# Attention scores and value products on TensorE tiles of 64 rows by 32 columns, with the value product split over two PSUM banks

## The edit

Scores, group scores and value products all use tiles of 64 rows by 32 columns. A score matmul is cut into four by keys, a group score matmul into four by queries. The value product of a step becomes eight matmuls: rows 0 to 63 of the keys add up in bank 6, rows 64 to 127 in bank 7, for every head. VectorE copies bank 6 and adds bank 7 to the copy, so that the next head's value product waits for that sum instead of for the division two heads back. The four transposes of a head go to bank 5, in steps 12 to 15; the group scores of the following head wait for the division that reads that bank. In the last head the output projection of the first batch begins two steps later, after the division of the head before.

```diff
--- before.py
+++ after.py
@@ -43,6 +43,7 @@
 CHUNKS = B * BC
 CT = CB * P
 KT = D // P
+QUARTERS = P // 32
 PARTS = 2
 HALF = P // 2
 SHIFT_AT = HALF - 1
@@ -61,7 +62,7 @@
 LOADS = 6
 G_FIRST = 3
 PAIRS = KB // 2
-TURNS_AT = (2, 12, 13, 14)
+TURNS_AT = (12, 13, 14, 15)
 X1_POOL = 2
 OUT_POOL = 7
 OUT_ROOT = 10
@@ -172,8 +173,8 @@
         s_half, s_gsum, s_vhead, s_gps, s_gmax, s_shT, s_shrow = map(
             sem, ("s_half", "s_gsum", "s_vhead", "s_gps", "s_gmax", "s_shT", "s_shrow"))
         s_shift = [sem(f"s_shift{n}") for n in range(2)]
-        s_scores, s_exp, s_pv, s_oT, s_otr, s_rden, s_out = map(
-            sem, ("s_scores", "s_exp", "s_pv", "s_oT", "s_otr", "s_rden", "s_out"))
+        s_scores, s_exp, s_pv, s_o0, s_oT, s_otr, s_rden, s_out = map(
+            sem, ("s_scores", "s_exp", "s_pv", "s_o0", "s_oT", "s_otr", "s_rden", "s_out"))
 
         e_token, e_tr, e_trc, e_wo, e_woc, e_ss = map(sem, ("e_token", "e_tr", "e_trc", "e_wo", "e_woc", "e_ss"))
         e_bn0, e_clip, e_bn, e_norm, e_x1, e_bn1 = map(sem, ("e_bn0", "e_clip", "e_bn", "e_norm", "e_x1", "e_bn1"))
@@ -905,12 +906,14 @@
 
             def copy_out(g, m):
                 dve.wait_ge(s_pv, g * KB + KB)
-                nc.vector.tensor_copy(oT[:, m % 2, :], ps[:, 6 + m % 2, :]).then_inc(s_oT, 1)
-
-            def divide(g, m):
+                nc.vector.tensor_copy(oT[:, m % 2, :], ps[:, 6, :]).then_inc(s_o0, 1)
+                dve.wait_ge(s_o0, g + 1)
+                nc.vector.tensor_tensor(oT[:, m % 2, :], oT[:, m % 2, :], ps[:, 7, :], ALU.add).then_inc(s_oT, 1)
+
+            def divide(g, m, bank=5):
 
                 dve.wait_ge(s_otr, (g + 1) * CB)
-                tokens = ps[:, 6 + m % 2, :].rearrange("p (j c i) -> p j c i", j=CB, c=QC)
+                tokens = ps[:, bank, :].rearrange("p (j c i) -> p j c i", j=CB, c=QC)
                 nc.vector.reciprocal(rden[:, m % 2, :, :], tokens[:, :, :, DH:DH + 1].rearrange("p j c o -> p j (c o)")
                                      ).then_inc(s_rden, 1)
                 dve.wait_ge(s_rden, g + 1)
@@ -943,8 +946,8 @@
 
 
             copy_out(HEADS - 2, 0)
+            divide(HEADS - 2, 0)
             turned(0)
-            divide(HEADS - 2, 0)
             for c in range(BC):
                 if c > 0:
                     turned(c)
@@ -956,7 +959,7 @@
             exp_map(0)
             clip_rows(0, BC)
             copy_out(HEADS - 1, 1)
-            divide(HEADS - 1, 1)
+            divide(HEADS - 1, 1, 7)
 
 
             def out_norm(b):
@@ -1182,8 +1185,11 @@
 
                 f, q0 = j // CB % 2, j // (2 * CB) * CT + j % CB * P
                 rows = slice(f * HALF, f * HALF + SHIFT_AT)
-                return nc.tensor.matmul(ps[:, bank, :], qT[m % 3][rows, q0:q0 + P], group_sums[rows, :],
-                                        start=True, stop=True)
+                for c in range(QUARTERS):
+                    last = nc.tensor.matmul(ps[c * VW:(c + 1) * VW, bank, :],
+                                            qT[m % 3][rows, q0 + c * VW:q0 + (c + 1) * VW], group_sums[rows, :],
+                                            start=True, stop=True)
+                return last
 
             def first_scores(n):
 
@@ -1197,6 +1203,7 @@
                 if pair == 0:
                     pe.wait_ge(s_gsum, g + 1)
                     pe.wait_ge(s_shrow, g)
+                    after(pe, s_out, g - 2)
                 pe.wait_ge(s_gmax, groups_of(g) + pair)
                 for f in range(2):
                     last = group_product(m, BLOCK_ORDER[2 * pair + f], 4 + f)
@@ -1247,8 +1254,10 @@
                 after(pe, s_exp, g * (2 * KB) + (kb * 2 + half - 1))
                 for n in range(2):
                     rows = slice(n * HALF, (n + 1) * HALF)
-                    last = nc.tensor.matmul(ps[:, half * 2 + n, :], kT[m % 3][rows, kb * P:(kb + 1) * P],
-                                            qT[m % 3][rows, half * CT:(half + 1) * CT], start=True, stop=True)
+                    for c in range(QUARTERS):
+                        k0 = kb * P + c * VW
+                        last = nc.tensor.matmul(ps[c * VW:(c + 1) * VW, half * 2 + n, :], kT[m % 3][rows, k0:k0 + VW],
+                                                qT[m % 3][rows, half * CT:(half + 1) * CT], start=True, stop=True)
                 last.then_inc(s_scores, 1)
 
             def weigh(g, m, kb):
@@ -1256,18 +1265,21 @@
                 pe.wait_ge(s_exp, g * (2 * KB) + (kb * 2 + 2))
                 if kb == 0:
                     pe.wait_ge(s_vhead, g + 1)
-                    after(pe, s_out, g - 1)
-
-                for c in range(QC):
-                    last = nc.tensor.matmul(ps[c * VW:(c + 1) * VW, 6 + m % 2, :], v_head[:, m % 2, kb, :],
-                                            probs[:, (m * KB + kb) % RING, c * CT:(c + 1) * CT], start=(kb == 0), stop=(kb == KB - 1))
+                    after(pe, s_oT, g)
+
+                for n in range(2):
+                    rows = slice(n * HALF, (n + 1) * HALF)
+                    for c in range(QC):
+                        last = nc.tensor.matmul(ps[c * VW:(c + 1) * VW, 6 + n, :], v_head[rows, m % 2, kb, :],
+                                                probs[rows, (m * KB + kb) % RING, c * CT:(c + 1) * CT],
+                                                start=(kb == 0), stop=(kb == KB - 1))
                 last.then_inc(s_pv, 1)
 
-            def turn_out(g, m, some=range(CB)):
+            def turn_out(g, m, bank, some=range(CB)):
 
                 pe.wait_ge(s_oT, g + 1)
                 for j in some:
-                    nc.tensor.transpose(ps[:, 6 + m % 2, j * P:(j + 1) * P],
+                    nc.tensor.transpose(ps[:, bank, j * P:(j + 1) * P],
                                         oT[:, m % 2, j * P:(j + 1) * P], ident_sb[:, :]).then_inc(s_otr, 1)
 
             def turn_attention(c):
@@ -1303,16 +1315,18 @@
                     elif not first:
                         weigh(g - 1, m - 1, KB - 1)
                     if kb == 1 and last:
-                        turn_out(g - 1, m - 1)
+                        turn_out(g - 1, m - 1, 5)
                     if kb in TURNS_AT and not first and not last:
-                        turn_out(g - 1, m - 1, (TURNS_AT.index(kb),))
+                        turn_out(g - 1, m - 1, 5, (TURNS_AT.index(kb),))
                     if kb == G_FIRST + PAIRS and not last:
                         turn_max(g + 1, m + 1, 4)
-                    if last and kb < 2 * BC:
+                    if last and kb == 2:
+                        pe.wait_ge(s_out, HEADS - 1)
+                    if last and 2 <= kb < 2 * BC + 2:
                         if kb % 2 == 0:
-                            turn_attention(kb // 2)
+                            turn_attention(kb // 2 - 1)
                         else:
-                            out_product(kb // 2, 4)
+                            out_product(kb // 2 - 1, 4)
 
             pe.wait_ge(s_memset, 9)
             pe.wait_ge(s_clipped, 4 * CHUNKS)
@@ -1324,7 +1338,7 @@
                     pe.wait_ge(s_memset, 11)
                 head(g, g, g == 0, g == HEADS - 1, loads_of(g + 1))
             weigh(HEADS - 1, HEADS - 1, KB - 1)
-            turn_out(HEADS - 1, HEADS - 1)
+            turn_out(HEADS - 1, HEADS - 1, 7)
 
             def turn_tokens(c):
```

## The program it belongs to

```python
sc = (-jnp.einsum('bhqi,bhki->bhqk', q[..., :1], k[..., :1])
      + jnp.einsum('bhqc,bhkc->bhqk', q[..., 1:], k[..., 1:])) / dh ** 0.5
at = jax.nn.softmax(sc, axis=-1)
out = jnp.einsum('bhqk,bhkc->bhqc', at, vv)
out = jnp.transpose(out, (0, 2, 1, 3)).reshape(B, T, d)
return _project(_exp_map(mu, out @ Wo.T))
```

## The kernel as it stood

| | |
|---|---|
| time, median of 3 runs | 1343.61 us (1341.55 to 1344.13) |
| the profiled execution: time, span | 1342.83 us, 1341.0 us |
| TensorE matmuls busy | 1212.6 us, 90% |
| TensorE weight loads busy | 376.4 us, 28% |
| ScalarE busy | 1147.6 us, 86% |
| VectorE busy | 650.5 us, 49% |
| GpSimd busy | 124.7 us, 9% |
| mean granted TensorE clock | 0.98 |

### Profiler output for the unedited kernel

How to read it: one execution, slowest core, us unless ns; L and a number is a source line. 1 busy time by engine, 2 the same in 40 slices (tenths; PEclk the granted TensorE clock), 3 DMA queues, 4 the chain that set the end, 5 groups by cost and what they waited for, 6 DMA issues and landing times.

```text
span 1341.0 us, 20323 instructions
## 1 busy us (share of the span) xinstructions
PE 1212.6 (90%) x7776; PEld 376.4 (28%) x7776; DVE 650.5 (49%) x1148; ACT 1147.6 (86%) x1390; POOL 124.7 (9%) x138
## 2 busy tenths in 40 slices
PE   0998989999999999999999999999999999878894
PEld 0543412222222222222222222222222223446563
DVE  6663433433444444334334444443343344598987
ACT  3564489999999999999999999999999998647572
POOL 2233310000000000000000000000000010130113
PEclk9998989999999999999999999999999999989998
DMA  5223210011000000000101000000101100000003
GB/s 182 53 72 100 65 33 25 24 34 30 30 26 24 24 24 24 24 24 24 34 30 30 27 24 24 24 24 24 25 24 34 31 7 1 1 0 1 1 16 110
DMA packets 33192, 44.90 MB, mean 33 GB/s; under 512 B 6727, under 2 KB 25031, under 8 KB 33095
## 3 DMA queue, kind: packets, MB, share of 16 engines
q1 hardware_dynamic: 33095, 43.61, 11.0%
HBM read 30.87 MB, written 12.58 MB: 32 GB/s over the span
## 4 chain that ended last, share of the span: by engine, by line
ACT 33%; issue 26%; PE 25%; DVE 13%; POOL 1%; SPq 1%; DMA 1%; ACTq 0%; DVEq 0%; POOLq 0%
ACT work L555 30%; PE ps L1262 9%; PE ps L1250 6%; PE ps L1151 3%; PE ps L1144 3%; DVE stats L671 3%; PE ps L1270 2%; DVE work L1037 1%; DVE v_sb L998 1%; DVE y_sb L998 1%; DVE y_sb L715 1%; DVE v_sb L900 1%; PE ps L1137 1%; DMA k_parts<-parts 1%; PE ps L1171 1%
## 5 line engine op out<-in xcount | busy, mean ns | idle before, releaser
L555 ACT ACTIVATE work<-ps 128x1024 f32<-128x1024 f32 x1024 | 969.6, 1022 | 32.3 <-PE ps L1250 23.9
L1262 PE MATMUL ps<-work,v_head 128*32 128x512 f32 x4096 | 547.6, 607 | 0.1
L807 DVE TENSOR_REDUCE group_max<-ps 128x2 f32<-128x1024 f32 x248 | 304.1, 1226 | 265.3 <-PE ps L1185 265.3
L1250 PE MATMUL ps<-q_two,k_two 64*128 64x512 f16 x1408 | 274.2, 389 | 29.8 <-ACT work L555 20.7
L1250 PEld LDWEIGHTS ps<-q_two,k_two 64*128 64x128 f16 x1408 | 67.3, 93 | 361.6 <-ACT work L555 316.5
L1250 PE MATMUL ps<-parts 64*128 64x512 f16 x640 | 124.6, 386 | 9.2 <-ACT work L555 6.5
L1262 PEld LDWEIGHTS ps<-work,v_head 128*32 128x32 f32 x4096 | 80.7, 108 | 123.8 <-issue 122.8
L335 POOL TENSOR_TENSOR v_head<-v_sb,one_col 128x256 f32<-128x256 f32 x32 | 19.5, 612 | 901.8 <-PE ps L1262 901.8
L914 DVE RECIPROCAL rden<-ps 128x16 f32<-128x16 f32 x32 | 8.2, 258 | 172.2 <-PE ps L1270 172.2
L1185 PE MATMUL ps<-group_sums,q_two 63*128 63x512 f16 x352 | 70.6, 379 | 7.2 <-DMA q_two<-q_parts 5.4
L1250 PEld LDWEIGHTS ps<-parts 64*128 64x128 f16 x640 | 30.9, 92 | 159.6 <-ACT work L555 140.9
(11 more groups left out here) (148 smaller groups left out, 949.9 us busy)
## 6 DMA issues: line engine op xcount, KB each, us to landing
k_two<-k_parts SPq DMA_DIRECT2D x44, 128.0 KB
x_sb<-in_x SPq DMA_DIRECT2D x8, 512.0 KB, 8.3
out<-y_sb SPq DMA_DIRECT2D x8, 512.0 KB, 2.9
q_parts<-parts SPq DMA_DIRECT2D x16, 240.0 KB, 2.4
k_parts<-parts SPq DMA_DIRECT2D x16, 240.0 KB, 2.4
k_two<-k_parts SPq DMA_DIRECT2D x44, 64.0 KB
q_two<-q_parts SPq DMA_DIRECT2D x44, 64.0 KB
k_two<-k_parts SPq DMA_DIRECT2D x44, 60.0 KB
```

The lines of the kernel that those rows point to most:

```text
L555: nc.scalar.activation(probs[:, (m * KB + kb) % RING, half * 2 * CT:(half + 1) * 2 * CT].rearrange("p (a q) -> p a q", a=2), ps[:, half * ...
L807: nc.vector.tensor_reduce(group_max[:, m % 2, j:j + CB + 1:CB], ps[:, 4:6, :], AX_X, ALU.max).then_inc(s_gmax, 1)
L1250: last = nc.tensor.matmul(ps[:, half * 2 + n, :], kT[m % 3][rows, kb * P:(kb + 1) * P], qT[m % 3][rows, half * CT:(half + 1) * CT], start= ...
L1262: last = nc.tensor.matmul(ps[c * VW:(c + 1) * VW, 6 + m % 2, :], v_head[:, m % 2, kb, :], probs[:, (m * KB + kb) % RING, c * CT:(c + 1) * ...
```

## Timing with the edit

Change in run time: +0.32%.

The changed kernel takes 1347.11 us (median of 8 runs, 1345.72 to 1348.86) against 1343.05 us before: a ratio of 1.0032, 95% interval 1.0021 to 1.0043. It is slower by 4.1 us; 10 us gained were forecast. The time lies inside the forecast range, on the other side of before.

The account below looks back on a forecast made before the run. ScalarE's exps were taken as the floor, with TensorE nearly full. 14 us won in the middle and 6 us at the ends, less 8 and 2, gave 10 us gained: 1334 us, between 1313 and 1370 us.

Parts of the forecast that it names:

- the wait: Head starts: value product waits for copy and addition; TensorE stands some 0.6 us, charged 0.25 us, 8 us over 31 heads.
- the two ends: First and last head, where TensorE has more to do: 6 us of the 18 us left there would be won.
- the middle: Middle of the heads: 4.29 us in 300, or 14 us over about 1000 us of heads, can be won.
- The bound was ScalarE: While the heads run: ScalarE's two exps, 1.9 us, are the floor; TensorE's step of 1.84 us falls below.
- Equal tiles let the engine overlap its seams: Between TensorE's scores and value products: three seams a step, about 0.15 us each, may overlap with one tile shape.
- More matmuls cost nothing: TensorE's steps: twelve instructions become 32, issued side by side; the opposite case, 0.1 us more a step, gives 1370 us.
- The later projection in the last head: Last head: the output projection, begun later, costs 2 us.

## Looking back

### Why the prediction was wrong

The change is slower by 4.1 us (1347.11 against 1343.05 us) because two large effects on the 32 heads cancel and the last head loses 3.8 us. The largest single cost, and the main cause that the gain never showed, is the wait for VectorE's copy and addition at the head of every head: with the addition left out the changed kernel took 1327.88 us, 19.2 us less, or 0.62 us for each of 31 heads. Against it stands a gain of about the same size, 17.9 us in the heads, that came with the equal tiles. Beside the forecast, the wait was 11 us dearer, the two ends came out nearly 8 us worse, and the middle gave 4 us more.

The account, from the two traces. "Heads" runs from the first exp to the copy of head 30, "last head" from there to the last copy:

| stretch | before | after | difference |
|---|---|---|---|
| heads | 956.76 us | 957.60 us | +0.84 |
| last head | 50.06 us | 53.13 us | +3.07 |
| last copy to last division | 1.71 us | 2.44 us | +0.73 |
| all else (start and end) | 332.47 us | 332.23 us | -0.24 |
| span | 1341.0 us | 1345.4 us | +4.40 |

Point by point:

- *The bound was ScalarE, at 1.9 us for two exps, with TensorE close behind.* Right for the changed kernel, only half right for the one before. After the change TensorE waits for ScalarE in ordinary steps (0.35 us in a step late in the last head), and steps that also hold group scores take 1.83 us each instead of 1.83 and 1.91 in turn. The exps of these steps, first in the changed kernel, then in the one before:

```profile
L556 ACT ACTIVATE work<-ps x17: 1018/1117/1142, 612.6 to 627.2; 128x1024 f32<-128x1024 f32 x17
```

```profile
L555 ACT ACTIVATE work<-ps x16: 1018/1023/1045, 614.4 to 628.4; 128x1024 f32<-128x1024 f32 x16
```

  The view gives the shortest, median and longest exp in ns and the first and last start. With their scores ready, exps start 0.91 us apart (17 starts in 14.6 us). In the kernel before they start 0.93 to 0.94 us apart in the same steps (16 starts in 14.0 us), though ScalarE's records leave no gap there; two exps keep step with TensorE's 1.83 and 1.91 us. So 295.71 us busy in 300 was not ScalarE's floor.
- *Equal tiles let the engine overlap its seams.* The mechanism was right, and the scores cut alone bear it out. With scores on 64 by 32 and the value product still on 128 by 32 a head took 31.24 us (30.72 us before the change); with both on 64 by 32 and no addition 30.16 us. The Trainium skill's page TensorEngine Tiling (Array Packing), section Key Properties, says that a change of the tiling mode drains the engine; the traces agree: from product to next scores 1.00 us with unequal tiles, 0.86 us with equal ones, and from scores to product 0.32 to 0.34 against 0.22 us. (The kernels compared here also differ in the banks of the value product and in where the transposes stand, so what the seams alone are worth in time is not isolated.) The size of a seam was too large in the prediction (0.15 us each, three a step); measured is 0.14 and 0.10 us, at the two places in a step where the tiles had differed.
- *Some 14 us could be won in the middle.* Too small: the exps' own stretches shrank as well, and without the addition the heads took 938.82 us, 17.9 us below before. The forecast took only ScalarE's idle time (4.29 us in 300) as what TensorE cost it; the exps were also started later than they could be, without a gap in the records.
- *More matmuls cost nothing, they are issued side by side.* Wrong. The scores cut alone made the kernel before 15.9 us slower (1359.03 us): each group of eight lasts 0.41 us where two took 0.39 us, and TensorE had next to no slack there. The change as a whole pays this back twice over (31.24 us a head with the scores cut alone, 30.16 us with everything cut and no addition), so it does not show in the result.
- *The wait costs 0.25 us a head, 8 us in all, because TensorE's new slack takes up the rest.* This is the step that failed: it cost 0.62 us a head. TensorE stands 0.54 us, much as forecast (0.6, with 0.9 us between two value products that are 0.80 us apart in the trace before the change), but ScalarE then stands 0.52 us. The scores stand behind the blocked product in TensorE's order, and ScalarE is only one exp behind them, so it soon has nothing to do. When TensorE goes on it can catch up; ScalarE can't: in the steps that follow it starts its exps as close as they come in any of these traces, 0.90 to 0.92 us apart, with the stand or without it. Two runs bear it out: the same wait put into the kernel before, where TensorE has no slack, cost 17.7 us, hardly less than the 19.2 us where it has (0.7 us of each is the last head's second pass); and the copy placed ahead of the sums of key groups, so that it starts 0.14 us sooner, gave back 3.9 us (1343.18 us), level with before.
- *The later projection in the last head costs 2 us, and 6 us are won at the two ends.* Mis-sized and mis-signed: the last head and its addition cost 3.8 us and nothing was won; for the 6 us the forecast gave no reason. The chain projection, exponential map, clip, last copy on VectorE sets that end. The projection ends 33.74 us after the copy of head 30, where before the change it ended 29.76 us after it, so it comes 4.0 us later; 0.9 us comes back because VectorE waits only 0.37 us instead of 1.27 us for ScalarE's root, which leaves the 3.1 us of the table. TensorE's granted clock fell to its lower level, 1.2 GHz, while TensorE stood for 5.99 us in this stretch (3.17 us before the change), and its mean from 1170 to 1180 us was 0.73 against 0.94. That does not set the end: the last value product ended at 1184.40 us, and the last copy began at 1185.13 us straight behind VectorE's own batch statistics. Putting the projection back took 1.8 us off that stretch in one run (1346.16 us in all) and 1.5 us in another where the division went into the chain (1347.09 us). How much of the 3.8 us can be had back stays open: no run restored the old order whole.

With 14 replaced by 17.9, 8 by 19.2, and 6 less 2 by minus 3.8, the sum is 5.1 us slower; the last addition, 0.7 us, stands in two of these terms, and without it the sum is 4.4 us. Measured are 4.1.

### What to carry to other kernels

In this kernel slack on the feeding engine did not repay time that the bound engine had already lost: price a new wait by how long the bound engine then stands, times how often, and not by what its feeder can catch up. Unify the tile shapes on both sides of a seam or leave them: cutting the scores alone cost 15.9 us here and brought nothing at the seams. An engine whose records leave no gap can still be held up by its feeder: compare how far apart its instructions start with how far apart they start when their input is ready. When an accumulator that alternated between two banks is made to use both at once, its evacuation becomes a serial step, so put it first on its engine (3.9 us here) and keep it to one pass.

### What the runs showed of the hardware

- Eight matmuls of 512 f16 columns on tiles of 64 by 32 lasted 0.41 us together, against 0.39 us for two on 64 by 128. Sixteen of f32 on 64 by 32 lasted 1.04 us against 1.06 us for eight on 128 by 32. A group of scores in fourfold pieces lasts only 0.02 us longer, and yet the kernel with the scores cut alone took 1.2% more time.
- Two groups of VectorE's clips that ran beside GpSimd's copies took 2.19 and 1.91 us instead of 1.38 us; the batch statistics between them kept their 1.40 us. The Trainium skill's GPSIMD Engine Reference, section Specifications, has GpSimd's SBUF interfaces shared with VectorE, with contention for VectorE instructions in a 2-port mode or with two SBUF inputs. The longer clips fit a contention of the two engines; no run here shows which mode the clip runs in.
- The same stretches vary between executions: from the start to the first exp it was 173.7 to 175.0 us in the five profiled executions of kernels with the changed tiles, whose code there is the same, so a difference of half a microsecond in that stretch says nothing.
